# The last unit of a graph-attention kernel: its four batches grouped 3 + 1 instead of 2 + 2

## The chip, the cores and the metric

The kernel runs on one Trainium2 chip, as one program on all 8 cores, each with a share of the batches of its own and without any exchange between them. The metric is the time on the device, in microseconds, of the slowest core.

## The reference

Each of 128 batches has 128 rows x of 384 numbers and a 128 x 128 adjacency matrix `adj` of zeros and ones. Two layers follow each other, and in each

- `m_left = h W_left^T` and `m_right = h W_right^T` ("sides" below);
- `u_left = h m_left^T / sqrt(384)`, `u_right` likewise ("scores"); above and on the diagonal the left score counts, below it the right one, each times the matching entry of `adj`;
- `attention = exp(u) * adj`, divided by its row sums;
- `h_lin = h W_lin^T + b` ("linear") and `ctx = attention h_lin` ("context");
- `h = relu(layer_norm(ctx) * a + b)`.

The output is `layernorm(x + h)` over the 384 columns, in float32.

## The kernel before

A core has 16 batches, worked on four at a time; one layer for one quad of batches is a *unit*, and there are 8 units. Unit 7, `LAST`, is layer 1 for the last quad; the diff touches only this unit and the work of unit 6 (called `v` there) that is interleaved with it.

**Number format.** Every product is made from a high part rounded to float32r and a low rest, in three matmuls: high x high, high x low, low x high (`three_passes`, lines 441 to 444). So each result that leaves PSUM is taken twice: ScalarE copies the high part out (`sides_high`, `linear_high`, `attention_high`) and VectorE subtracts it for the low part (`sides_low`, `attention_low`; for `linear` it is GpSimd's `linear_low`, and in the last unit for batches 2 and 3 VectorE's `linear_low_last`).

**TensorE.** `sides(u, k)` multiplies a 128 x 128 weight block with the h of all batches in its group: 9 matmuls (3 chunks of the 384 inputs, three passes each), 512 columns wide in an ordinary unit. In the last unit the quad is cut by `halves` into two groups of two batches, so there are 12 sides of 256 columns: 0 to 5 for batches 0 and 1, 6 to 11 for batches 2 and 3. `linear(u, b)` is 9 matmuls of 384 columns, `scores(u, b)` 9 of 256, `context(u, b)` 3 of 386 or 384. `soft_parts` says which batches go through one softmax together; in the last unit it is {0, 1}, {2}, {3}.

**PSUM.** Sides and linears share a ring of four banks, in the order `RING_ORDER_LAST`. A matmul group waits until VectorE has taken what stood in its bank four places earlier (`wait_bank`). Batch 3's scores reuse batch 0's place, and contexts alternate between two banks.

**What sets the order.** Nothing is reordered at run time: each engine works through a list written out by hand, and semaphores are its only waits. The lists of the last unit begin at lines 588 (TensorE), 772 (ScalarE), 1089 (VectorE) and 1273 (GpSimd). `norm_parts` treats the four batches of the last unit one at a time: VectorE's `layer_stats` and `layer_moments`, GpSimd's `deviation` (a power), VectorE's `layer_den`, `layer_scale`; then batches 0 and 1 go over ScalarE and GpSimd (`normalise`, `scale_a`, `shift_b`, `relu_out`, `add_residual`) and batches 2 and 3 over VectorE (`scale_a`, `affine`, `add_residual`). The output norm follows (`output_stats`, `output_moments`, GpSimd's `output_rstd`, then `end_norm` on ScalarE or, for batch 3, on VectorE), and a store for each batch.

Of the kernel before, what the change touches and what calls it, by code (L numbers as in the profile page):

```python
# [26 lines left out]
QB = 4  # L27


def gnn_attention_resnorm_kernel(nc, x_nat, x0_t, x_t, adj_pair, w0_blocks, w1_side, w_lin_t, rows, cols, out):  # L30
# [6 lines left out]
    HC = H // P  # L37
# [21 lines left out]
    LAST = NU - 1  # L59
# [16 lines left out]
    def halves(u):  # L76
        return [range(0, 2), range(2, 4)] if u == LAST else [range(QB)]

    def soft_parts(u):
        return [range(0, 2), range(2, 3), range(3, 4)] if u == LAST else [range(QB)]  # L80
# [21 lines left out]
    def groups(u):  # L102
# [4 lines left out]
    RING_ORDER_LAST = ([("g", k) for k in range(0, 6)]  # L107
                       + [("l", 0), ("l", 1)]
                       + [("g", k) for k in range(6, 10)]
                       + [("l", 2)]  # L110
                       + [("g", k) for k in range(10, 12)]
                       + [("l", 3)])
# [28 lines left out]
    with ctx:  # L141
# [298 lines left out]
        def _(pe):  # L440
# [147 lines left out]
            u, v = LAST, LAST - 1  # L588
# [12 lines left out]
            scores(u, 1)  # L601
            linear(u, 1)
            sides(u, 6)
            sides(u, 7)
            context(u, 0)
            sides(u, 8)
            context(u, 1)
            sides(u, 9)
            linear(u, 2)
            sides(u, 10)  # L610
            sides(u, 11)
            scores(u, 2, range(HC - 1))
            scores(u, 3, range(HC - 1))
            scores(u, 2, range(HC - 1, HC))
            scores(u, 3, range(HC - 1, HC))
            linear(u, 3)
            context(u, 2)
# [3 lines left out]
        def _(act):  # L621
# [153 lines left out]
            sides_high(u, 0)  # L775
            sides_high(u, 1)
            take_context(v, 2)
            sides_high(u, 2)
            take_context(v, 3)
            output_norm(v - 1, [1])  # L780
            sides_high(u, 3)
            output_norm(v - 1, [2])
            sides_high(u, 4)
            output_norm(v - 1, [3])
            sides_high(u, 5)
            normalise(v, 1)
            linear_high(u, 0)
            normalise(v, 2)
            normalise(v, 3)
            exponentials(u, 0)  # L790
            linear_high(u, 1)
            attention_high(u, 0)
            sides_high(u, 6)
            sides_high(u, 7)
            sides_high(u, 8)
            sides_high(u, 9)
            normalise(u, 0)
            normalise(u, 1)
            sides_high(u, 10)
            sides_high(u, 11)  # L800
            linear_high(u, 2)
            relu_out(0)
            exponentials(u, 1)
            exponentials(u, 2)
            relu_out(1)
            attention_high(u, 1)
            attention_high(u, 2)
            linear_high(u, 3)
            output_norm(v, [0])
            output_norm(v, [1])  # L810
            output_norm(v, [2])
# [6 lines left out]
        def _(dve):  # L818
# [271 lines left out]
            layer_stats(v, 0)  # L1090
            layer_stats(v, 1)
            layer_moments(v, 0)
            sides_low(u, 0)
            sides_low(u, 1)
            layer_stats(v, 2)
            layer_den(v, 0)
            scale_a(v, [0])
            layer_scale(v, 0)
            layer_stats(v, 3)
            sides_low(u, 2)  # L1100
            layer_bias(v, 0)
# [3 lines left out]
            sides_low(u, 3)  # L1105
            sides_low(u, 4)
            sides_low(u, 5)
            linear_sum(u, 0)
            output_stats(v, 0)
            layer_den(v, 1)  # L1110
            layer_scale(v, 1)
            layer_bias(v, 1)
            select_scores(u, 0)
            mask_scores(u, 0)
            linear_sum(u, 1)
            attention(u, 0)
            add_residual(v, [1])
            attention_low(u, 0)
            sides_low(u, 6)
            output_stats(v, 1)  # L1120
            sides_low(u, 7)
            add_residual(v, [2])
            layer_stats(u, 0)
            output_stats(v, 2)
            layer_moments(u, 0)
            layer_stats(u, 1)
            layer_moments(u, 1)
            layer_den(u, 0)
            layer_scale(u, 0)
            layer_bias(u, 0)  # L1130
            sides_low(u, 8)
            layer_den(u, 1)
            add_residual(v, [3])
            layer_scale(u, 1)
            layer_bias(u, 1)
            sides_low(u, 9)
            output_stats(v, 3)
            output_moments(v, 0)
            sides_low(u, 10)
            linear_sum(u, 2)  # L1140
            sides_low(u, 11)
            linear_low_last(2)
            select_scores(u, 1)
            select_scores(u, 2)
            mask_scores(u, 1)
            mask_scores(u, 2)
            attention(u, 1)
            output_bias(v, 0)
            attention(u, 2)
            output_stats(u, 0)  # L1150
            attention_low(u, 1)
            attention_low(u, 2)
            output_moments(u, 0)
            linear_low_last(3)
            layer_stats(u, 2)
            output_stats(u, 1)
            layer_moments(u, 2)
            layer_stats(u, 3)
            scale_a(u, [2])
            layer_den(u, 2)  # L1160
            layer_moments(u, 3)
            output_moments(u, 1)
            layer_scale(u, 2)
            scale_a(u, [3])
            affine(u, [2])
            output_bias(u, 0)
            layer_den(u, 3)
            add_residual(u, [2])
            layer_scale(u, 3)
            output_bias(u, 1)  # L1170
            output_stats(u, 2)
# [9 lines left out]
        def _(pool):  # L1181
# [107 lines left out]
            output_rstd(v, 0)  # L1289
            shift_b(u, 1)  # L1290
# [48 lines left out]
```

## Time and profile before

| | us |
|---|---|
| median of 3 runs | 223.57 |
| lowest, highest of the runs | 223.35, 248.23 |
| the profiled execution's own time | 223.7 |
| its span on the slowest core (core 4) | 221.6 |
| spans of the 8 cores | 219.8 to 221.6 |
| mean granted clock of the cores | 0.981 to 0.987 |

The span runs from a core's first to its last instruction; 2.1 us of the execution's time lie around it. All rows below are of core 4. PE stands for TensorE's matmuls, PEld for its weight loads, DVE for VectorE, ACT for ScalarE, POOL for GpSimd. The duration that a row gives for a matmul is longer than the time that it holds the engine, as the matmuls are pipelined; what a matmul costs in a stream is read from one start to the next.

### The profile page before, as it was taken

The numbers are of one execution on the slowest core, as the hardware profiler recorded it, in microseconds if no ns is written. First come the engines' busy times: TensorE is split into PE (matmuls) and PEld (weight loads), VectorE is DVE, ScalarE is ACT, GpSimd is POOL, SyncE is SP. The second block draws the span as 40 slices with busy tenths as digits, with TensorE's granted clock in tenths as the row PEclk, the third lists the DMA queues.
The fourth block names the chain that finished last, engine by engine and source line by source line (L and its number), as shares of the span: only waits on it lengthen the run. The fifth ranks groups of instructions, "written<-read, shape, count | busy, mean of one in ns | idle before, by whom it ended". The sixth has DMA issues, their size and how long they took to land.

```text
span 221.6 us, 3323 instructions; the slowest of 8 cores (219.8 to 221.6 us)
## 1 busy us (share of the span) xinstructions
PE 208.8 (94%) x1171; PEld 186.3 (84%) x1171; DVE 159.6 (72%) x357; ACT 112.1 (51%) x208; POOL 105.8 (48%) x117
## 2 busy tenths in 40 slices
PE   7899999999999999999999999999999999999920
PEld 2588998899888998899888997899888998999910
DVE  0657765469643886469689974759679986999994
ACT  2557544540548325540578218780468227762761
POOL 2008447253273713263239691264139754397931
PEclk9999999999999999999999999999999999999995
DMA  5996950200134003340223000900130035120033
GB/s 146 280 308 215 282 169 0 95 4 0 49 77 163 1 4 79 71 133 0 53 67 121 1 0 13 271 2 0 47 78 21 0 82 207 57 88 0 0 142 142
DMA packets 11264, 19.22 MB, mean 87 GB/s; under 512 B 1776, under 2 KB 8816, under 8 KB 11248
## 3 DMA queue, kind: packets, MB, share of 16 engines
q1 hardware_dynamic: 10960, 18.62, 27.7%
q10 hardware_dynamic: 288, 0.39, 0.6%
q8 instruction: 9, 0.15, 0.3%
q14 instruction: 7, 0.06, 0.1%
HBM read 12.72 MB, written 3.15 MB: 72 GB/s over the span
## 4 chain that ended last, share of the span: by engine, by line
PE 77%; DVE 13%; issue 3%; ACT 2%; DMA 2%; POOLq 0%; POOL 0%; DVEq 0%; ACTq 0%
PE ps_r L444 18%; PE ps_r L442 18%; PE ps_r L443 18%; PE ps_u L442 4%; PE ps_u L443 4%; PE ps_u L444 4%; PE ps_c L546 2%; DMA z_t<-w_blocks 2%; PE ps_c L548 2%; PE ps_c L547 2%; DVE stat_o L989 2%; DVE y L981 1%; DVE y L967 1%; DVE lin L853 1%; PE ps_r L487 1%
## 5 line engine op out<-in xcount | busy, mean ns | idle before, releaser
L842 DVE TENSOR_TENSOR g_lo<-ps_r,g_hi 128x512 fp32r<-128x512 f32 (+1 forms) x54 | 33.5, 628 | 33.9 <-ACT g_hi L662 33.8
L444 PE MATMUL ps_r<-h_hi,ws_lo 128*128 128x512 f32 (+1 forms) x156 | 57.2, 367 | 0.0
L442 PE MATMUL ps_r<-h_hi,ws_hi 128*128 128x512 f32 (+1 forms) x156 | 57.1, 366 | 0.0
L443 PE MATMUL ps_r<-h_lo,ws_hi 128*128 128x512 f32 (+1 forms) x156 | 56.9, 365 | 0.0
L1189 POOL TENSOR_TENSOR lin_lo<-lin,lin_hi 128x384 fp32r<-128x384 f32 x30 | 29.1, 982 | 51.6 <-ACT lin_hi L672 51.6
L662 ACT ACTIVATE g_hi<-ps_r 128x512 fp32r<-128x512 f32 (+1 forms) x54 | 29.2, 547 | 28.3 <-PE ps_r L444 25.1
L1184 POOL TENSOR_TENSOR h_lo<-h,h_hi 128x512 fp32r<-128x512 f32 x21 | 29.3, 1406 | 21.0 <-ACT h_hi L631 21.0
L444 PEld LDWEIGHTS ps_r<-h_hi,ws_lo 128*128 128x128 f32 x156 | 29.3, 188 | 5.0
L672 ACT ACTIVATE lin_hi<-lin 128x384 fp32r<-128x384 f32 x31 | 15.5, 523 | 35.7 <-DVE lin L853 35.7
L443 PEld LDWEIGHTS ps_r<-h_lo,ws_hi 128*128 128x128 f32 x156 | 29.3, 188 | 4.2
L442 PEld LDWEIGHTS ps_r<-h_hi,ws_hi 128*128 128x128 f32 x156 | 29.3, 188 | 3.9
L442 PE MATMUL ps_r<-wl_hi,h_hi 128*128 128x384 f32 x96 | 32.3, 337 | 0.0
L444 PE MATMUL ps_r<-wl_hi,h_lo 128*128 128x384 f32 x96 | 32.2, 336 | 0.0
L443 PE MATMUL ps_r<-wl_lo,h_hi 128*128 128x384 f32 x96 | 32.2, 336 | 0.0
L442 PE MATMUL ps_u<-g_hi,h_hi 128*128 128x256 f32 x96 | 26.8, 280 | 0.0
L443 PE MATMUL ps_u<-g_lo,h_hi 128*128 128x256 f32 x96 | 26.6, 277 | 0.0
L444 PE MATMUL ps_u<-g_hi,h_lo 128*128 128x256 f32 x96 | 26.5, 276 | 0.0
L442 PEld LDWEIGHTS ps_u<-g_hi,h_hi 128*128 128x128 f32 x96 | 18.0, 188 | 0.4 <-DVE g_lo L842 0.4
L442 PEld LDWEIGHTS ps_r<-wl_hi,h_hi 128*128 128x128 f32 x96 | 18.0, 188 | 0.4 <-DVE wl_lo L834 0.3
L443 PEld LDWEIGHTS ps_r<-wl_lo,h_hi 128*128 128x128 f32 x96 | 18.0, 188 | 0.1
L444 PEld LDWEIGHTS ps_u<-g_hi,h_lo 128*128 128x128 f32 x96 | 18.0, 188 | 0.0
L443 PEld LDWEIGHTS ps_u<-g_lo,h_hi 128*128 128x128 f32 x96 | 18.0, 188 | 0.0
(103 smaller groups left out, 355.8 us busy)
## 6 DMA issues: line engine op xcount, KB each, us to landing
h<-z_t SPq DMA_DIRECT2D x64, 48.0 KB, 1.9
h<-x_t SPq DMA_DIRECT2D x3, 768.0 KB, 8.3
x_res<-x_nat SPq DMA_DIRECT2D x3, 768.0 KB, 6.9
out<-y SPq DMA_DIRECT2D x2, 768.0 KB, 4.2
y<-w_lin_t SPq DMA_DIRECT2D x2, 576.0 KB, 7.4
masks<-adj_pair SPq DMA_DIRECT2D x4, 256.0 KB, 3.7
adj_nat<-adj_pair SPq DMA_DIRECT2D x4, 256.0 KB, 5.3
h<-x_t SPq DMA_DIRECT2D x3, 256.0 KB, 5.6
```

What stands on the lines that cost most here:

```text
L442: pe.matmul(out_ap, a_hi, b_hi, start=first, stop=False)
L443: pe.matmul(out_ap, a_hi, b_lo, start=False, stop=False)
L444: return pe.matmul(out_ap, a_lo, b_hi, start=False, stop=last)
L546: pe.matmul(o, ps[0], lins[0], start=True, stop=False)
L547: pe.matmul(o[:, 0:H], ps[0], lins[1], start=False, stop=False)
L548: pe.matmul(o, ps[1], lins[0], start=False, stop=True).then_inc(ctx_done, 1)
L662: nc.scalar.activation(g_hi[:, m, bs.start:bs.stop, side * S:(side + 1) * S], group_bank(u, k, bs), ACT.Copy).then_inc(g_hi_done, 1)
L672: nc.scalar.activation(lin_hi[u % 2][:, b, 0:H], lin_sum(u, b), ACT.Copy).then_inc(lin_hi_done, 1)
L842: nc.vector.tensor_tensor(g_lo[at], group_bank(u, k, bs), g_hi[at].bitcast(fp32), ALU.subtract).then_inc(g_lo_done, 1)
L989: nc.vector.bn_stats(stat_o[u % 2][:, b, 0:6], y[u % 2][:, b, 0:H]).then_inc(stats_o_done, 1)
L1184: nc.gpsimd.tensor_tensor(split_chunk(h_lo, u, c), h32_chunk(u, c), split_chunk(h_hi, u, c).bitcast(fp32), ALU.subtract).then_inc(h_lo_don ...
L1189: nc.gpsimd.tensor_tensor(lin_lo[u % 2][:, b, :], lin32[:, b, :], lin_hi[u % 2][:, b, 0:H].bitcast(fp32), ALU.subtract).then_inc(lin_lo_do ...
```

## The change

The last unit is cut into batches 0 to 2 and batch 3. Sides 0 to 5 become 384 columns wide and sides 6 to 11 128 columns; batches 0, 1 and 2 go through one softmax, and batch 3 through another, where there were three. The ring's order and the four lists follow: TensorE does `scores(2)`, `linear(1)` and `linear(2)` ahead of sides 6 to 11, and `context(2)` ahead of the last chunk of `scores(3)`; the other lists are arranged anew around that. The number of side matmuls (108), their columns in all, and all linears, scores and contexts stay as they are; the store queue's list is not touched. In the diff, VectorE's and ScalarE's lists are cut to what the prediction speaks of.

```diff
     def halves(u):
-        return [range(0, 2), range(2, 4)] if u == LAST else [range(QB)]
+        return [range(0, 3), range(3, 4)] if u == LAST else [range(QB)]
 
     def soft_parts(u):
-        return [range(0, 2), range(2, 3), range(3, 4)] if u == LAST else [range(QB)]
+        return halves(u)
...
-    RING_ORDER_LAST = ([("g", k) for k in range(0, 6)]
-                       + [("l", 0), ("l", 1)]
-                       + [("g", k) for k in range(6, 10)]
-                       + [("l", 2)]
-                       + [("g", k) for k in range(10, 12)]
-                       + [("l", 3)])
+    RING_ORDER_LAST = ([("g", k) for k in range(0, 6)] + [("l", b) for b in range(3)]
+                       + [("g", k) for k in range(6, 12)] + [("l", 3)])
...
             linear(u, 0)
             scores(u, 0)
             scores(u, 1)
+            scores(u, 2)
             linear(u, 1)
+            linear(u, 2)
             sides(u, 6)
             sides(u, 7)
             context(u, 0)
             sides(u, 8)
+            sides(u, 9)
             context(u, 1)
-            sides(u, 9)
-            linear(u, 2)
             sides(u, 10)
             sides(u, 11)
-            scores(u, 2, range(HC - 1))
             scores(u, 3, range(HC - 1))
-            scores(u, 2, range(HC - 1, HC))
+            context(u, 2)
             scores(u, 3, range(HC - 1, HC))
             linear(u, 3)
-            context(u, 2)
             context(u, 3)
...  (ScalarE, its end)
             normalise(u, 0)
+            sides_high(u, 11)
             normalise(u, 1)
-            sides_high(u, 10)
-            sides_high(u, 11)
-            linear_high(u, 2)
+            exponentials(u, 1)
             relu_out(0)
-            exponentials(u, 1)
-            exponentials(u, 2)
-            relu_out(1)
+            linear_high(u, 3)
             attention_high(u, 1)
-            attention_high(u, 2)
-            linear_high(u, 3)
             output_norm(v, [0])
             output_norm(v, [1])
+            relu_out(1)
             output_norm(v, [2])
             output_norm(v, [3])
             end_norm(0)
...  (VectorE, its end)
-            select_scores(u, 1)
-            select_scores(u, 2)
+            layer_stats(u, 2)
             mask_scores(u, 1)
-            mask_scores(u, 2)
+            layer_moments(u, 2)
+            scale_a(u, [2])
+            output_bias(v, 0)
             attention(u, 1)
-            output_bias(v, 0)
-            attention(u, 2)
+            linear_low_last(3)
+            layer_den(u, 2)
+            attention_low(u, 1)
+            layer_scale(u, 2)
+            affine(u, [2])
+            layer_stats(u, 3)
+            add_residual(u, [2])
             output_stats(u, 0)
-            attention_low(u, 1)
-            attention_low(u, 2)
+            layer_moments(u, 3)
             output_moments(u, 0)
-            linear_low_last(3)
-            layer_stats(u, 2)
             output_stats(u, 1)
-            layer_moments(u, 2)
-            layer_stats(u, 3)
-            scale_a(u, [2])
-            layer_den(u, 2)
-            layer_moments(u, 3)
+            scale_a(u, [3])
             output_moments(u, 1)
-            layer_scale(u, 2)
-            scale_a(u, [3])
-            affine(u, [2])
+            layer_den(u, 3)
             output_bias(u, 0)
-            layer_den(u, 3)
-            add_residual(u, [2])
             layer_scale(u, 3)
+            output_stats(u, 2)
             output_bias(u, 1)
-            output_stats(u, 2)
             affine(u, [3])
             output_moments(u, 2)
             add_residual(u, [3])
...  (GpSimd)
             scale_a(v, 1)
-            linear_low(u, 0)
             shift_b(v, 1)
             scale_a(v, 2)
             shift_b(v, 2)
-            linear_low(u, 1)
+            linear_low(u, 0)
             scale_a(v, 3)
             shift_b(v, 3)
+            linear_low(u, 1)
             deviation(u, 0)
             deviation(u, 1)
             scale_a(u, 0)
             shift_b(u, 0)
+            output_rstd(v, 0)
+            deviation(u, 2)
             scale_a(u, 1)
-            output_rstd(v, 0)
             shift_b(u, 1)
             add_residual(0)
             add_residual(1)
+            deviation(u, 3)
             output_rstd(u, 0)
-            deviation(u, 2)
-            deviation(u, 3)
             output_rstd(u, 1)
```

## Rows read from the trace of the kernel before

**Rows 1.** The page, section 1: busy us of each engine, share, instructions.
```profile
PE 208.8 (94%) x1171; PEld 186.3 (84%) x1171; DVE 159.6 (72%) x357; ACT 112.1 (51%) x208; POOL 105.8 (48%) x117
```

**Rows 2.** Two stretches: length; busy us of PE, PEld, DVE, ACT, POOL; clock; DMA.
```profile
191.20:211.84 20.64, 20.43 (x142) 19.05 (x140) 19.39 (x62) 12.13 (x30) 16.97 (x19) 1.00 0.11 39
211.84:221.60 9.76, 0.00 (x1) 0.00 (x0) 6.51 (x25) 3.21 (x5) 2.71 (x5) 0.68 0.43 161
```

**Rows 3.** Matmuls in order of time: start us, us; `linear(0)` to `scores(0)`, `sides(6)` to `context(0)`.
```profile
191.21 0.34 PE L442 MATMUL ps_r<-wl_hi,h_hi 128*128 128x384 f32 x1
...
192.80 0.28 PE L442 MATMUL ps_u<-g_hi,h_hi 128*128 128x256 f32 x1
...
196.41 0.28 PE L442 MATMUL ps_r<-h_hi,ws_hi 128*128 128x256 f32 x1
...
198.54 0.34 PE L553 MATMUL ps_c<-lin_hi,p_hi 128*128 128x386 f32 x1
```

**Rows 4.** Matmuls of an ordinary unit's sides, 512 columns: first and sixth in a stream.
```profile
156.71 0.39 PE L442 MATMUL ps_r<-h_hi,ws_hi 128*128 128x512 f32 x1
...
157.85 0.39 PE L444 MATMUL ps_r<-h_hi,ws_lo 128*128 128x512 f32 x1
```

**Rows 5.** Weight loads in order of time, two that follow a wait, each with its successor.
```profile
186.87 0.19 PEld L546 LDWEIGHTS ps_c<-lin_hi,p_hi 128*128 128x128 f32 x1 [0.35 <-ACT y L702]
186.97 0.19 PEld L547 LDWEIGHTS ps_c<-lin_lo,p_hi 128*128 128x128 f32 x1
...
211.22 0.19 PEld L558 LDWEIGHTS ps_c<-lin_lo,p_hi 128*128 128x128 f32 x1 [0.38 <-DVE lin_lo L859]
211.33 0.19 PEld L560 LDWEIGHTS ps_c<-lin_hi,p_lo 128*128 128x128 f32 x1
```

**Rows 6.** Matmuls around TensorE's stalls in the last unit, in order of time.
```profile
184.19 0.34 PE L558 MATMUL ps_c<-lin_lo,p_hi 128*128 128x384 f32 x1
184.69 0.45 PE L560 MATMUL ps_c<-lin_hi,p_lo 128*128 128x386 f32 x1 [0.16 <-DVE p_lo L891]
...
186.44 0.28 PE L444 MATMUL ps_r<-h_hi,ws_lo 128*128 128x256 f32 x1
186.90 0.41 PE L546 MATMUL ps_c<-lin_hi,p_hi 128*128 128x386 f32 x1 [0.17 <-ACT y L702]
...
209.67 0.34 PE L513 MATMUL ps_r<-bias_lo,row_mean 128*128 128x384 f32 x1
...
211.50 0.34 PE L560 MATMUL ps_c<-lin_hi,p_lo 128*128 128x386 f32 x1
```

**Rows 7.** ScalarE in order of time: batch 2's and 3's `attention_high`, then `linear_high(3)`.
```profile
209.50 0.60 ACT L690 ACTIVATE p_hi<-ps_u 128x128 fp32r<-128x128 f32 x2
210.04 0.49 ACT L672 ACTIVATE lin_hi<-ps_r 128x384 fp32r<-128x384 f32 x1
```

**Rows 8.** VectorE and GpSimd behind the last context, in order of time.
```profile
211.56 0.54 DVE L989 BATCH_NORM_STATS2 stat_o<-y 128x6 f32<-128x384 f32 x1
...
212.62 0.60 DVE L959 SCALAR_TENSOR_TENSOR ps_c<-ps_c,mv,row_tab 128x384 f32<-128x384 f32 x1
...
215.78 0.61 DVE L967 SCALAR_TENSOR_TENSOR ps_c<-ps_c,k_ln,row_tab 128x384 f32<-128x384 f32 x1
...
218.08 0.55 POOL L1206 TENSOR_TENSOR rstd_o<-mv_o,exponents 128x1 f32<-128x1 f32 x1 [0.98 <-DVE mv_o L998]
...
218.67 0.48 DVE L1011 TENSOR_SCALAR y<-y,mv_o,rstd_o 128x384 f32<-128x384 f32 x1 [0.67 <-POOL rstd_o L1206]
```

**Rows 9.** Context 1's last matmul, and GpSimd's residual adds of batches 0 and 1.
```profile
200.82 0.34 PE L560 MATMUL ps_c<-lin_hi,p_lo 128*128 128x386 f32 x1
...
208.55 2.00 POOL L1223 TENSOR_TENSOR y<-y,h 128x384 f32<-128x384 f32 x2
```

**Rows 10.** VectorE's element-wise passes over PSUM: one of 512 columns, one of 128.
```profile
183.94 0.69 DVE L891 TENSOR_TENSOR p_lo<-ps_u,p_hi 128x512 fp32r<-128x512 f32 x1 [0.73 <-ACT p_hi L690]
...
209.50 0.29 DVE L883 TENSOR_TENSOR ps_u<-ps_u,masks 128x128 f32<-128x128 f32 x1
```

More of the change, by code:

```diff
@@ L775, in _ @@
             sides_high(u, 0)
+            output_norm(v - 1, [1])
             sides_high(u, 1)
+            sides_high(u, 2)
             take_context(v, 2)
-            sides_high(u, 2)
             take_context(v, 3)
-            output_norm(v - 1, [1])
+            normalise(v, 1)
             sides_high(u, 3)
             output_norm(v - 1, [2])
+            output_norm(v - 1, [3])
             sides_high(u, 4)
-            output_norm(v - 1, [3])
             sides_high(u, 5)
-            normalise(v, 1)
-            linear_high(u, 0)
             normalise(v, 2)
             normalise(v, 3)
+            linear_high(u, 0)
             exponentials(u, 0)
+            attention_high(u, 0)
             linear_high(u, 1)
-            attention_high(u, 0)
             sides_high(u, 6)
@@ L795, in _ @@
             sides_high(u, 8)
+            linear_high(u, 2)
             sides_high(u, 9)
+            sides_high(u, 10)
             normalise(u, 0)
+            sides_high(u, 11)
             normalise(u, 1)
-            sides_high(u, 10)
-            sides_high(u, 11)
-            linear_high(u, 2)
+            exponentials(u, 1)
             relu_out(0)
-            exponentials(u, 1)
-            exponentials(u, 2)
-            relu_out(1)
+            linear_high(u, 3)
             attention_high(u, 1)
-            attention_high(u, 2)
-            linear_high(u, 3)
             output_norm(v, [0])
             output_norm(v, [1])
+            relu_out(1)
             output_norm(v, [2])
@@ L1090, in _ @@
             layer_stats(v, 0)
+            sides_low(u, 0)
             layer_stats(v, 1)
             layer_moments(v, 0)
-            sides_low(u, 0)
             sides_low(u, 1)
             layer_stats(v, 2)
+            sides_low(u, 2)
             layer_den(v, 0)
+            layer_scale(v, 0)
             scale_a(v, [0])
-            layer_scale(v, 0)
+            layer_bias(v, 0)
             layer_stats(v, 3)
-            sides_low(u, 2)
-            layer_bias(v, 0)
             affine(v, [0])
@@ L1105, in _ @@
             sides_low(u, 3)
+            layer_den(v, 1)
+            layer_scale(v, 1)
             sides_low(u, 4)
             sides_low(u, 5)
+            layer_bias(v, 1)
+            add_residual(v, [1])
             linear_sum(u, 0)
             output_stats(v, 0)
-            layer_den(v, 1)
-            layer_scale(v, 1)
-            layer_bias(v, 1)
+            output_stats(v, 1)
             select_scores(u, 0)
+            add_residual(v, [2])
             mask_scores(u, 0)
+            output_stats(v, 2)
@@ L1115, in _ @@
             linear_sum(u, 1)
             attention(u, 0)
-            add_residual(v, [1])
+            add_residual(v, [3])
             attention_low(u, 0)
+            linear_sum(u, 2)
             sides_low(u, 6)
-            output_stats(v, 1)
+            layer_stats(u, 0)
+            layer_moments(u, 0)
             sides_low(u, 7)
[L1122 to L1125, printed above, removed]
+            sides_low(u, 8)
@@ L1126, in _ @@
+            layer_den(u, 0)
             layer_stats(u, 1)
+            layer_scale(u, 0)
             layer_moments(u, 1)
-            layer_den(u, 0)
-            layer_scale(u, 0)
             layer_bias(u, 0)
-            sides_low(u, 8)
+            sides_low(u, 9)
+            sides_low(u, 10)
+            linear_low_last(2)
+            sides_low(u, 11)
+            output_stats(v, 3)
             layer_den(u, 1)
-            add_residual(v, [3])
             layer_scale(u, 1)
+            output_moments(v, 0)
@@ L1135, in _ @@
+            select_scores(u, 1)
             layer_bias(u, 1)
[L1136 to L1142, printed above, removed]
-            select_scores(u, 1)
-            select_scores(u, 2)
+            layer_stats(u, 2)
             mask_scores(u, 1)
-            mask_scores(u, 2)
+            layer_moments(u, 2)
+            scale_a(u, [2])
```

## The prediction

> **What bounds the kernel now.** I read the page first: TensorE is busy for 94% of the span, far ahead of VectorE's 72% [rows 1]. An average says little about one unit, so I then cut the last unit into stretches. From 191.20 to 211.84 us TensorE is busy for 20.43 of 20.64 us, but VectorE for 19.39 too; from 211.84 us on TensorE has nothing left, and VectorE and GpSimd work off what hangs on the last contexts, until the end of the span at 221.6 [rows 2]. So the end is set by two things in a row: how long TensorE needs for its list, and how long the tail behind the last context is. The change touches both, and nothing before 181.8 us.
>
> For TensorE I looked in the list of its matmuls not at durations but at the distance between starts. Nine matmuls of 384 columns (`linear(0)`) take 192.80 - 191.21 = 1.59 us, 0.1767 each; the eighteen of 256 columns in sides 6 and 7 take 198.54 - 196.41 = 2.13 us, 0.1183 each [rows 3]; five steps of 512 columns take 1.14 us, 0.228 each [rows 4]. Between 256 and 384 columns this is proportional to the columns, at 0.46 ns each, with nothing fixed beside it.
>
> **Term 1, the width of the sides.** Before: 108 matmuls at 0.1183 = 12.78 us. After: 54 of 384 columns at 0.1767 = 9.54 us, and 54 of 128 columns, a width that no row shows. By columns alone one would cost 0.059 us, 3.2 us for the 54, and the change would be neutral. But each matmul also needs its own 128 x 128 weight block, which is loaded beside the matmul before it. Where a wait has left a load without cover, the next load starts 0.10 us (186.87 to 186.97) and 0.11 us (211.22 to 211.33) later [rows 5]. A load therefore holds the loader for some 0.105 us. Under 256 columns (0.118) that fits; under 128 columns (0.059) it does not, and the stream should run at the pace of the loads. The lower end for this mechanism is 0.105, the upper end 0.118 (the pace at which loads and 256 columns are seen to run together). I take 0.11, between the two rows: 54 x 0.11 = 5.94, in sum 9.54 + 5.94 - 12.78 = **+2.7 us** (+2.4 and +3.1 at the ends). Outside it the ends are 0.059 (no cost, rival B) and the 0.228 to 0.236 us of a matmul four times as wide (rival A).
>
> A rule stands against this reading in part. The Trainium skill, "TensorE: Matmul & The Clock Gate", section on the back-to-back issue gap, gives about 81 ns for each matmul in a stream of loads and matmuls at 128 columns, and 131 ns at 512. The trace shows 228 ns at 512 columns, so I do not use that pair; with 81 ns, as an estimate, term 1 would be +1.1 us instead of +2.7.
>
> **Term 2, TensorE's stalls.** Two early ones go. `context(v, 0)` waits for the low attention of unit 6: 0.50 us between starts where 0.18 is the pace, 0.32 lost; `context(v, 2)` waits for its bank: 0.46 instead of 0.12, 0.34 lost [rows 6]. In the new list sides 0 to 2 stand ahead of these and are 0.53 us longer each (9 x (0.1767 - 0.1183)), which covers both: -0.66 us. At the end, six steps from 209.67 to 211.50 take 1.83 us where 1.06 is the pace, 0.77 lost. There the new list is worse: ScalarE's `attention_high(u, 1)` now stands behind `linear_high(u, 3)`, which cannot start before `linear(3)` is done. So TensorE stands still for about the 0.49 us of that copy and the 0.30 of the next [rows 7], plus 0.2 for the pipe's drain and the hand-overs, and then up to 0.3 for `linear_low_last(3)` and `attention_low(u, 1)`: some 1.3 us, +0.5. The single softmax of three batches is new too. It has `linear(1)`, `linear(2)` and sides 6 and 7 as cover: 2 x 1.59 + 18 x 0.11 = 5.2 us, against two instructions of ScalarE and four of VectorE at some 0.56 us (384 columns, between the 0.69 and 0.29 of [rows 10]), 3.4 us in all. What stands between them on VectorE (`add_residual`, `output_stats`, `linear_sum`) adds some 1.5; it fits, barely. Sum: **-0.2 us**, with -0.7 and +0.6 as ends, as the cover of the new softmax is thin.
>
> **Term 3, the tail.** One expects a shorter tail, since `context(2)` comes a whole `linear(3)` earlier. Counting VectorE's passes over 384 columns from `layer_stats(u, 3)` to the end does not bear this out. Before there are ten: `layer_stats(3)`, `scale_a` and `affine` of 2 and 3, `add_residual` and `output_stats` of 2 and 3, `end_norm`. After there are ten again: `scale_a(2)` and `affine(2)` have left, and `output_stats` of batches 0 and 1 have come in, since their contexts are later. The difference is 2 x 0.54 - 0.60 - 0.61 [rows 8]: **-0.1 us**. The end itself stays: GpSimd's power 0.55, VectorE's last pass 0.48, the store.
>
> ScalarE and GpSimd only move steps. Each ScalarE pass is shorter than the TensorE group beside it; GpSimd is free for 3.7 us of 20.6 [rows 2], so its moved `linear_low` steps cost nothing as long as contexts 0 and 1 start 4 us later, as they now do. If they were not in time, the contexts would wait. The store queue keeps its order and starts each store with the norm that it waits for.
>
> **Sum:** +2.7 - 0.2 - 0.1 = +2.4 us. The profiled execution took 223.7 us and would take 226.1; it lies 0.13 us over the median of the runs, so I forecast **226.0 us**, 1.1% slower.
>
> **Rival A, 128 columns run at a quarter of the rate: 232.7 us.** The price is 54 x 0.236 = 12.74 us (four times 0.059, about the 0.228 of a 512-column matmul [rows 4]) instead of 5.94, +9.5 in term 1 and +9.2 in all. It decides from 0.148 us per matmul on, where the sum passes 2%. The place is sides 6 to 11 alone. For it speaks that no matmul in this trace is narrower than 256 columns, so nothing shows that the rate holds there; against it, that from 256 columns up the rate is the same. [...]
>
> **Rival B, the loads stay hidden: 223.1 us.** If two loads can be under way at once (a load's row lasts 0.19 us, and they do overlap [rows 5]), narrow matmuls go by columns and term 1 is zero. VectorE, nearly as full as TensorE, then gains the instructions that the joint softmax saves: four passes of 0.42 + 0.29 + 0.29 become 0.56 + 0.29, -0.6 us, while the sides' 12 x 0.42 become 6 x 0.56 + 6 x 0.29, +0.1. Against it speaks the 0.10 to 0.11 us from load to load.
>
> **Rival C, GpSimd's path of batches 0 and 1 ends last: 227.2 us.** From context 1's last matmul at 200.82 to the end of the second residual add at 210.55 it takes 9.7 us [rows 9]. In the new list TensorE has between these contexts and the end of context 3 only sides 10 and 11 (2.0), `scores(3)` (1.0), `context(2)` (0.5), `linear(3)` (1.9), the stall (1.3) and `context(3)` (0.5), 7.2 us. So `add_residual(1)` ends 2.5 us behind context 3, while VectorE comes to `output_stats(u, 1)` after some 1.8 us, with `scale_a(3)` queued behind it, and on GpSimd `deviation(u, 3)` stands behind that add. From 1.8 us on each us of lateness is one of the end; with the chain behind it I put +1.2 on the forecast.
>
> **Chances and numbers.** Forecast 54% (224.7 to 227.2), A 17% (231.5 to 234), B 17% (222.6 to 224.6), C 12% (226.5 to 228.5). The range 223.2 to 229.0 takes in the forecast, C and most of B, and leaves out A and 3% of B. Two per cent, 4.5 us, is about what a measurement of this kernel can tell from no change: slower by more than that (over 228.0) are A and a quarter of C, 0.20; faster by that much (under 219.1) nothing here gives, 0.02; within it 0.78.
>
> **What would show it.** In the new trace: starts of the 128-column matmuls 0.105 to 0.118 us apart (0.059 is B, over 0.2 is A), and their loads back to back; sides 6 to 11 in some 6 us; no stall at `context(v, 0)` and `context(v, 2)`; about 1.3 us lost around `context(3)`, behind `linear_high(3)`; from the last context to the last VectorE pass the 7.3 us of now (211.84 to 219.15 [rows 2, 8]), and no wait of VectorE for GpSimd ahead of `output_stats(1)` (if there is one, C). The forecast is wrong if a pace other than the loads' rules the narrow stream, or if `context(0)` waits for the joint softmax.

## The result, and the profile after

The kernel with the 3 + 1 grouping takes 225.58 us (median of 6 runs, 224.76 to 226.61); the kernel before, run beside it, takes 223.5. The ratio is 1.0094 with a 95% interval of [1.0069, 1.0118], so the change costs 2.1 us (1.5 to 2.6), within 2% of no change. The profiled execution took 224.76 us, its slowest core (core 5) has a span of 223.0, and all rows of after below are of that core.

The page of after, section 1, busy us of each engine (share of the span, instructions), answers to [rows 1]:

```profile
PE 209.8 (94%) x1171; PEld 188.3 (84%) x1171; DVE 159.8 (72%) x353; ACT 111.5 (50%) x206; POOL 108.1 (48%) x117
```

Averages hardly move: TensorE has 1.0 us more and VectorE four instructions fewer. The stretches tell more. Columns as in [rows 2]: the first is the last unit from `linear(0)` on, the second the narrow sides with the two contexts among them, the third the tail.

```profile
191.00:213.70 22.70, 21.47 (x150) 20.44 (x148) 18.38 (x61) 11.74 (x28) 15.61 (x18) 1.00 0.10 35
200.46:207.49 7.03, 7.03 (x61) 7.03 (x61) 4.80 (x19) 3.19 (x9) 1.98 (x3) 1.00 0.00 0
213.70:223.00 9.30, 0.00 (x0) 0.00 (x0) 6.23 (x22) 3.14 (x5) 3.72 (x7) 0.54 0.45 169
```

From 200.46 to 207.49 the loader is busy for all of 7.03 us, as are the matmuls, and the granted clock is 1.00, the level of 2.4 GHz. In the first stretch TensorE has idle time that it did not have before: 21.47 of 22.70 us are busy, where it was 20.43 of 20.64 [rows 2].

TensorE's matmuls of after in order of time (start us, us, engine, line, tile): the first wide side, the start of `context(v, 0)`, two narrow sides up to `context(0)`, and the end of the list.

```profile
181.02 0.34 PE L438 MATMUL ps_r<-h_hi,ws_hi 128*128 128x384 f32 x1
...
184.15 0.34 PE L549 MATMUL ps_c<-lin_hi,p_hi 128*128 128x386 f32 x1
...
185.21 0.34 PE L438 MATMUL ps_r<-h_hi,ws_hi 128*128 128x384 f32 x1
...
200.46 0.22 PE L438 MATMUL ps_r<-h_hi,ws_hi 128*128 128x128 f32 x1
200.51 0.28 PE L439 MATMUL ps_r<-h_lo,ws_hi 128*128 128x128 f32 x1
...
202.30 0.28 PE L440 MATMUL ps_r<-h_hi,ws_lo 128*128 128x128 f32 x1
202.41 0.40 PE L549 MATMUL ps_c<-lin_hi,p_hi 128*128 128x386 f32 x1
202.64 0.34 PE L554 MATMUL ps_c<-lin_lo,p_hi 128*128 128x384 f32 x1
...
210.87 0.34 PE L509 MATMUL ps_r<-bias_lo,row_mean 128*128 128x384 f32 x1
212.00 0.41 PE L549 MATMUL ps_c<-lin_hi,p_hi 128*128 128x386 f32 x1 [0.80 <-ACT p_hi L685]
212.38 0.44 PE L554 MATMUL ps_c<-lin_lo,p_hi 128*128 128x384 f32 x1
213.25 0.44 PE L556 MATMUL ps_c<-lin_hi,p_lo 128*128 128x386 f32 x1 [0.43 <-DVE p_lo L884]
```

Four readings. Two wide sides take 184.15 - 181.02 = 3.13 us, 0.174 a matmul. `context(v, 0)` and `context(v, 1)`, six matmuls from 184.15 to 185.21, run at 0.177 us each: no stall. The narrow stream takes (202.30 - 200.51) / 16 = 0.112 us a matmul, and `context(0)` behind it starts without a wait. The end of the list is slow: three steps, from the last start of `linear(3)` at 210.87 to that of `context(3)` at 213.25, take 2.38 us, where three at pace are 0.53.

The accounting of the unit, each time read from start to start:

| us | before | after | difference |
|---|---|---|---|
| the 12 sides | 12.73 | 9.38 + 5.86 | +2.5 |
| first side to the last start of `context(3)` | 29.64 | 32.23 | +2.6 |
| of this, all that isn't sides | 16.91 | 16.99 | +0.1 |
| last start of `context(3)` to the end of VectorE's last pass | 7.65 | 7.46 | -0.2 |
| sum | 37.29 | 39.69 | +2.4 |

The other cores agree: this sum is 37.27 to 37.29 us on the eight cores of before and 39.69 to 39.71 on those of after. The profiled core of after reached its first side of unit 7 at 181.02 us and that of before at 181.86, which lies ahead of all that the change touches; so the two spans differ by 1.4 us only, while the unit has 2.4 more. Below, "the unit" is this stretch, from the first side of unit 7 to the end of VectorE's last pass.

### The profile page after: what moved, and what is told of

Same layout as the page of the kernel before. It is cut to its first block, busy times and chain, and to the rows that moved or that the text cites. A ratio compares the mean times of both kernels' runs of the same rounds, so it can differ in the third digit from the quotient of the medians.

```text
span 223.0 us, 3316 instructions; the slowest of 8 cores (222.3 to 223.0 us)
## 1 busy us (share of the span) xinstructions
PE 209.8 (94%) x1171; PEld 188.3 (84%) x1171; DVE 159.8 (72%) x353; ACT 111.5 (50%) x206; POOL 108.1 (48%) x117
## 4 chain that ended last, share of the span: by engine, by line
PE 91%; DMA 3%; DVE 2%; issue 1%; ACT 1%; POOLq 0%; POOL 0%; SPq 0%
PE ps_r L440 22%; PE ps_r L439 22%; PE ps_r L438 22%; PE ps_u L438 5%; PE ps_u L439 5%; PE ps_u L440 5%; DMA h<-x_t 3%; PE ps_c L542 2%; PE ps_c L544 2%; PE ps_c L543 2%; PE ps_r L483 1%; DVE stat_o L982 1%; DVE ps_c L960 1%; PE ps_c L549 0%; DVE den L916 0%
## 5 line engine op out<-in xcount | busy, mean ns | idle before, releaser
L440 PE MATMUL ps_r<-h_hi,ws_lo 128*128 128x512 f32 (+2 forms) x156 | 58.1, 372 | 0.0
L439 PE MATMUL ps_r<-h_lo,ws_hi 128*128 128x512 f32 (+2 forms) x156 | 57.9, 371 | 0.0
L438 PE MATMUL ps_r<-h_hi,ws_hi 128*128 128x512 f32 (+2 forms) x156 | 57.9, 371 | 0.0
L835 DVE TENSOR_TENSOR g_lo<-ps_r,g_hi 128x512 fp32r<-128x512 f32 (+2 forms) x54 | 33.6, 629 | 33.1 <-ACT g_hi L657 33.0
L1178 POOL TENSOR_TENSOR lin_lo<-lin,lin_hi 128x384 fp32r<-128x384 f32 x30 | 30.2, 1020 | 49.6 <-ACT lin_hi L667 49.6
L657 ACT ACTIVATE g_hi<-ps_r 128x512 fp32r<-128x512 f32 (+2 forms) x54 | 29.1, 547 | 26.8 <-PE ps_r L440 24.4
L1189 POOL TENSOR_TENSOR sd<-mv,exponents 128x2 f32<-128x2 f32 (+2 forms) x14 | 10.7, 767 | 16.6 <-DVE mv L902 16.6
```

The lines of the kernel that those rows point to most:

```text
L438: pe.matmul(out_ap, a_hi, b_hi, start=first, stop=False)
L439: pe.matmul(out_ap, a_hi, b_lo, start=False, stop=False)
L440: return pe.matmul(out_ap, a_lo, b_hi, start=False, stop=last)
L657: nc.scalar.activation(g_hi[:, m, bs.start:bs.stop, side * S:(side + 1) * S], group_bank(u, k, bs), ACT.Copy).then_inc(g_hi_done, 1)
L835: nc.vector.tensor_tensor(g_lo[at], group_bank(u, k, bs), g_hi[at].bitcast(fp32), ALU.subtract).then_inc(g_lo_done, 1)
L1178: nc.gpsimd.tensor_tensor(lin_lo[u % 2][:, b, :], lin32[:, b, :], lin_hi[u % 2][:, b, 0:H].bitcast(fp32), ALU.subtract).then_inc(lin_lo_do ...
```

## The experiments

Two theories stood against each other for the sides: in the forecast's, a narrow matmul costs what its weight load costs, about 0.11 us whatever its width; in the rival's, its time goes with its columns, at a rate that is half the one of wide matmuls (0.112 us at 128 columns). For the late stall the prediction blamed ScalarE's order; the rival was VectorE's list.

**e1_pad256.** After, with sides 6 to 11 computed 256 columns wide.

```diff
                     o = group_bank(u, k, bs)
+                    if u == LAST and half == 1:
+                        cols = slice(2 * S, 4 * S)
+                        o = group_bank(u, k, range(2, 4))
```

> The changed kernel, with sides 6 to 11 computed 256 columns wide (batches 2 and 3) instead of 128; the columns of batch 2 are not read by anyone. Theory (each narrow matmul waits for its weight load): the 54 matmuls go from 0.112 us to 0.118 us apart, +0.3 us on the changed kernel's 225.6, so 225.9 us. Rival (narrow matmuls are slow by their columns or by a format with more passes, 0.112 us being a rate of 0.87 ns a column): twice the columns take twice the time, +6.0 us, 231.6 us.

It took 226.47 us, ratio 1.0133 [1.0089, 1.0177]. The matmuls of the narrow sides in that run, 15 steps apart:

```profile
201.00 0.28 PE L438 MATMUL ps_r<-h_hi,ws_hi 128*128 128x256 f32 x1
...
202.76 0.28 PE L438 MATMUL ps_r<-h_hi,ws_hi 128*128 128x256 f32 x1
```

That is 0.117 us each. Twice the columns cost 0.005 us a matmul: the columns of batch 2 come almost free, and the rival falls. The unit has 40.04 to 40.05 us on the eight cores, 0.35 more than in after, near the 0.3 expected.

**e2_half64.** After, with sides 6 to 11 only 64 columns wide.

```diff
                     o = group_bank(u, k, bs)
+                    if u == LAST and half == 1:
+                        cols = slice(3 * S, 3 * S + S // 2)
+                        o = ps_r[:, ring_place(u, "g", k) % RING, 3, 0:S // 2]
```

> The changed kernel, with sides 6 to 11 computed for only the first 64 of batch 3's 128 columns (half of that work is left out, the other half of the columns holds old numbers). Theory (loads set the pace): starts stay 0.11 us apart and the time stays at 225.6 us. Rival (0.87 ns a column): 0.056 us apart, -3.0 us, 222.6 us.

It took 229.45 us, ratio 1.0253 [1.0176, 1.0330]: neither theory had a slower kernel with less work. The matmuls of 64 columns on its slowest core (core 7), an early and a late stretch of 16 steps each:

```profile
201.77 0.27 PE L439 MATMUL ps_r<-h_lo,ws_hi 128*128 128x64 f32 x1
...
203.55 0.28 PE L440 MATMUL ps_r<-h_hi,ws_lo 128*128 128x64 f32 x1
...
207.40 0.40 PE L439 MATMUL ps_r<-h_lo,ws_hi 128*128 128x64 f32 x1
...
210.81 0.40 PE L440 MATMUL ps_r<-h_hi,ws_lo 128*128 128x64 f32 x1
```

The early stretch has 0.111 us a matmul: half the columns of after, the same pace. On the pace the theory of loads holds and the rival falls a second time. The late stretch has 0.213 us. The stretches of that core, columns as in [rows 2], show what changed between them:

```profile
200.00:206.20 6.20, 6.20 (x50) 6.20 (x49) 4.98 (x15) 2.56 (x7) 3.08 (x4) 1.00 0.00 0
206.20:211.00 4.80, 4.80 (x23) 4.80 (x23) 1.85 (x8) 1.12 (x3) 1.31 (x2) 0.50 0.00 0
```

TensorE is busy throughout, but its granted clock fell from 1.00 to 0.50, from 2.4 to 1.2 GHz, after sides 6 to 9 had gone by at 64 columns a load, with contexts among them. So the miss in the time is the clock's, not the load's. The cores of two other executions of this run bear it out: those whose mean clock stayed at 0.984 or 0.985 have spans of 222.3 to 223.4 us, where after's profiled execution has 222.3 to 223.0, and those with a mean clock of 0.963 to 0.972 have 225.1 to 228.1 us. Why the clock fell here and not in after stays open.

**e3_split.** The kernel before, with each matmul of sides 6 to 11 done as two of 128 columns. Nothing else of the change is in it: this is its suspected cost alone, for 108 matmuls.

```diff
-                for c in range(HC):
-                    o = group_bank(u, k, bs)
...
+                parts = [range(2, 3), range(3, 4)] if u == LAST and half == 1 else [bs]
+                for part in parts:
+                    cols = slice(part.start * S, part.stop * S)
+                    for c in range(HC):
+                        o = group_bank(u, k, part)
...
```

> The kernel before, in its own order, with each of the 54 matmuls of sides 6 to 11 issued as two of 128 columns (batch 2, then batch 3), so 108 narrow matmuls with a load each. Theory (0.1115 us for each, by the load): 108 x 0.1115 - 54 x 0.1183 = +5.65 us on TensorE, 229 us, and sides 6 to 11 take 12.0 us instead of 6.4. Rival (what cost time in the changed kernel is its new order, not the narrow matmul itself): the columns in all are the same, so TensorE's time stays and the kernel is at 223.5 us.

It took 229.04 us, ratio 1.0235 [1.0189, 1.0281]. Its matmuls, from the first of sides 6 to the first of `context(0)`, 36 steps:

```profile
197.12 0.22 PE L442 MATMUL ps_r<-h_hi,ws_hi 128*128 128x128 f32 x1
...
201.09 0.39 PE L556 MATMUL ps_c<-lin_hi,p_hi 128*128 128x386 f32 x1
```

That is 0.110 us each, where one of 256 columns takes 0.118 [rows 3]. The 108 narrow ones take some 11.9 us instead of the 6.4 of 54 wide ones, and the kernel is 5.2 us slower by the clock, as is the unit in the trace (a median of 42.48 us over the cores instead of 37.28). The price of a narrow side is shown without the rest of the change.

**e4_high_first.** After, with batch 3's `attention_high` ahead of `linear_high` on ScalarE.

```diff
-            linear_high(u, 3)
             attention_high(u, 1)
+            linear_high(u, 3)
```

> The changed kernel, with ScalarE's attention_high(1) ahead of linear_high(3). Theory of the prediction (TensorE's stall ahead of context 3 is there because attention_high stands behind linear_high): the stall from the last matmul of linear(3) to the first of context 3 falls by 0.3 to 0.5 us, from 1.13 us between starts. Rival (VectorE's own list delays the softmax of batch 3: attention(1) stands behind scale_a(2)): attention_high starts only 0.1 to 0.2 us earlier, linear_high(3) goes behind it and TensorE's stall stays within 0.2 us of what it was.

One run took 226.14 us. ScalarE's two copies and TensorE's end of the list in it:

```profile
212.88 0.28 ACT L685 ACTIVATE p_hi<-ps_u 128x128 fp32r<-128x128 f32 x1 [0.32 <-DVE ps_u L876]
213.06 0.48 ACT L667 ACTIVATE lin_hi<-ps_r 128x384 fp32r<-128x384 f32 x1
```

```profile
212.27 0.34 PE L509 MATMUL ps_r<-bias_lo,row_mean 128*128 128x384 f32 x1
213.69 0.41 PE L549 MATMUL ps_c<-lin_hi,p_hi 128*128 128x386 f32 x1 [1.07 <-ACT lin_hi L667]
```

The gap ahead of `context(3)` grew, from 212.00 - 210.87 = 1.13 to 1.42 us. ScalarE now waits 0.32 us for VectorE's `attention` (L876) and so does `linear_high` behind it. VectorE's rows of after, with what ended an idle time in brackets, show why that pass is late, and what comes behind it:

```profile
210.55 0.63 DVE L952 SCALAR_TENSOR_TENSOR ps_c<-ps_c,mv,row_tab 128x384 f32<-128x384 f32 x1
...
211.15 0.29 DVE L876 TENSOR_TENSOR ps_u<-ps_u,masks 128x128 f32<-128x128 f32 x1
211.76 0.56 DVE L852 TENSOR_TENSOR lin_lo<-ps_r,lin_hi 128x384 fp32r<-128x384 f32 x1 [0.32 <-ACT lin_hi L667]
212.24 0.75 DVE L916 SCALAR_TENSOR_TENSOR den<-sd,eps_s 128x1 f32<-128x1 f32 x1
212.92 0.28 DVE L884 TENSOR_TENSOR p_lo<-ps_u,p_hi 128x128 fp32r<-128x128 f32 x1
```

`attention` stands behind `scale_a(2)` (L952, 0.63 us), and `attention_low` (L884) behind `layer_den(2)` (L916), which takes 0.75 us for 128 x 1 numbers. The last start of `context(3)` is at 214.66 us in e4, 2.39 behind that of `linear(3)`, as in after: `layer_den(2)` begins later there and takes 0.35 us only, but ends at 214.40 us, together with GpSimd's pass beside it (213.53 to 214.39). e5 moves both of VectorE's passes forward, and e8 changes `layer_den` itself.

**e5_softmax_first.** After, with e4's order on ScalarE, and on VectorE batch 3's softmax ahead of batch 2's `scale_a`, and `attention_low` ahead of `layer_den(2)`.

```diff
             select_scores(u, 1)
+            mask_scores(u, 1)
             layer_bias(u, 1)
             layer_stats(u, 2)
-            mask_scores(u, 1)
             layer_moments(u, 2)
+            attention(u, 1)
             scale_a(u, [2])
             output_bias(v, 0)
-            attention(u, 1)
             linear_low_last(3)
-            layer_den(u, 2)
             attention_low(u, 1)
+            layer_den(u, 2)
             layer_scale(u, 2)
```

> The changed kernel, with batch 3's softmax ahead of batch 2's layer norm on VectorE (mask_scores ahead of layer_bias and layer_stats(2), attention ahead of scale_a(2), attention_low ahead of layer_den(2)) and attention_high ahead of linear_high(3) on ScalarE. Theory (VectorE's list makes TensorE wait around context 3, and a layer_den that takes 0.75 us beside a GpSimd pass instead of 0.15 adds to it): of the 1.85 us lost around context 3 some 0.7 to 1.0 go, and the end comes 0.4 to 0.8 us earlier, 224.8 to 225.2 us. Rival (the tail's work on VectorE sets the end, whenever context 3 comes): context 3 is earlier but the end stays, 225.6 us.

It took 225.66 us, ratio 1.0091 [1.0061, 1.0122]: no gain. Its last matmuls, the end of `linear(3)` and of `context(3)`:

```profile
211.79 0.34 PE L509 MATMUL ps_r<-bias_lo,row_mean 128*128 128x384 f32 x1
...
214.04 0.36 PE L556 MATMUL ps_c<-lin_hi,p_lo 128*128 128x386 f32 x1
```

2.25 us lie between them instead of 2.38, and from 211.79 to the end of VectorE's last pass it is 10.03 us, where after has 220.71 - 210.87 = 9.84. In this run `attention_high` stands behind ScalarE's `relu_out` (212.32 us, 0.53 behind the last start of `linear(3)`), and on VectorE another small step now lies beside a pass of GpSimd (212.35 to 213.22 us), `output_bias(v, 0)`:

```profile
212.73 0.51 DVE L998 SCALAR_TENSOR_TENSOR nb_o<-mv_o,rstd_o 128x4 f32<-128x4 f32 x1
```

In after it took 0.15 us; here it ends with that pass, and `linear_low_last(3)` starts behind it, at 213.16. What was put off on VectorE comes in the tail, which is 7.78 us instead of 7.46. The order alone gives nothing back.

**e6_short_stats.** After, with `output_stats` of batches 0 and 1 over 128 of their 384 columns.

```diff
-                nc.vector.bn_stats(stat_o[u % 2][:, b, 0:6], y[u % 2][:, b, 0:H])...
+                w = P if u == LAST and b in POOL_RES else H
+                nc.vector.bn_stats(stat_o[u % 2][:, b, 0:6], y[u % 2][:, b, 0:w])...
```

> The changed kernel, with output_stats of batches 0 and 1 of the last unit over 128 of the 384 columns (two thirds of these two sums are left out, so the norm of these batches is another). Theory (VectorE's passes stand one behind another in the tail): each pass is 0.25 to 0.3 us shorter and the end comes about 0.5 us earlier, 225.1 us. Rival (batch 3's own chain, with GpSimd's powers in it, sets the end): nothing, 225.6 us.

It took 225.37 us, ratio 1.0082 [1.0056, 1.0108]. VectorE's rows of the two shortened passes and of the last one:

```profile
215.67 0.28 DVE L983 BATCH_NORM_STATS2 stat_o<-y 128x6 f32<-128x128 f32 x1
...
216.10 0.25 DVE L983 BATCH_NORM_STATS2 stat_o<-y 128x6 f32<-128x128 f32 x1
...
220.75 0.48 DVE L1005 TENSOR_SCALAR y<-y,mv_o,rstd_o 128x384 f32<-128x384 f32 x1 [0.66 <-POOL rstd_o L1196]
```

The last start of `context(3)` is at 214.16 in this run, so the tail is 221.23 - 214.16 = 7.07 us instead of 7.46. The two passes are 0.28 and 0.25 us, about 0.5 less in all than at 0.52 each, and the tail is 0.4 shorter, on all eight cores (7.06 to 7.08 us, where after has 7.46 or 7.47): it is VectorE's queue. By the clock the 0.4 us can't be told from after.

**e7_before_early.** The kernel before, with sides 3 moved ahead of `context(v, 2)` and the other lists to match: the early stall taken out without any narrow side.

```diff
             sides(u, 2)
-            context(v, 2)
             sides(u, 3)
+            context(v, 2)
             context(v, 3)
```

> The kernel before, widths and softmaxes as they were, with sides(3) ahead of context(v, 2) on TensorE and the two other lists to match, so that context(v, 2) finds its bank free. Theory (the early stalls of the old order are lost time that the new order of the change got back): TensorE ends 0.3 to 0.4 us earlier and the kernel takes 223.2 us, 0.15% less, which may not stand out of the noise; in the trace the gap of 0.46 us at context(v, 2) is gone. Rival (VectorE is as full as TensorE there): the time moves to a later wait, 223.5 us.

It took 223.36 us, ratio 0.9988 [0.9970, 1.0007]. The last matmul of sides 3 and the first of `context(v, 2)`:

```profile
188.40 0.28 PE L444 MATMUL ps_r<-h_hi,ws_lo 128*128 128x256 f32 x1
188.51 0.34 PE L546 MATMUL ps_c<-lin_hi,p_hi 128*128 128x386 f32 x1
```

They stand 0.11 us apart where they stood 0.46 apart [rows 6]; the stall is gone. From `context(v, 0)` to the last start of `context(3)` the list takes 27.26 us instead of 27.52. The 0.26 us come through to the end: the unit has 36.83 to 37.03 us on the eight cores, a median of 37.02, instead of 37.27 to 37.29. By the clock alone they can't be told from nothing, as the interval allows 0.7 us less as well as 0.2 more.

**e8_one_input.** After, with three small steps of the last unit, `layer_den`, `layer_bias` and `output_bias`, written as a `tensor_scalar` whose second operand is a scalar per partition, in place of a `scalar_tensor_tensor` with two tensors. The one of `layer_den`:

```diff
-                nc.vector.scalar_tensor_tensor(den[n][:, part], sd[n][:, part], DDOF, eps_s[n][:, part],
-                                               ALU.mult, ALU.add).then_inc(den_done, 1)
+                if u == LAST:
+                    nc.vector.tensor_scalar(den[n][:, part], sd[n][:, part], DDOF, eps_s[n][:, part],
+                                            ALU.mult, ALU.add).then_inc(den_done, 1)
...
```

> The changed kernel, same order, with layer_den, layer_bias and output_bias of the last unit written as tensor_scalar (one tensor and one scalar column from SBUF) instead of scalar_tensor_tensor (two tensors from SBUF); the sums are the same. Theory (a VectorE instruction with two inputs from SBUF stands still until the GpSimd pass beside it is over): layer_den(2) takes 0.15 instead of 0.75 us, attention_low(1) and context 3 come 0.5 to 0.6 us earlier, and the end 0.2 to 0.6 us earlier, 225.0 to 225.4 us. Rival (that layer_den waits for something else, its own inputs for instance): it stays at 0.7 us, and so does the time, 225.6 us.

It took 225.50 us, ratio 1.0079 [1.0051, 1.0107]. What stood against it in after is GpSimd's pass beside `layer_den(2)`:

```profile
212.12 0.86 POOL L1205 TENSOR_TENSOR y<-y,row_tab 128x384 f32<-128x384 f32 x1
212.94 1.82 POOL L1212 TENSOR_TENSOR y<-y,h 128x384 f32<-128x384 f32 x2
```

In after VectorE's step ran from 212.24 to 212.99 and GpSimd's from 212.12 to 212.98: they end together. In e8 the same pass of GpSimd lies beside the new form, first GpSimd's row and then VectorE's:

```profile
213.54 0.86 POOL L1217 TENSOR_TENSOR y<-y,row_tab 128x384 f32<-128x384 f32 x1
```

```profile
213.66 0.20 DVE L917 TENSOR_SCALAR den<-sd,eps_s 128x1 f32<-128x1 f32 x1
```

0.20 us instead of 0.75, with GpSimd's pass as long as before. That the two-tensor form is slow by itself, whatever runs beside it, is excluded by after's own trace, where `layer_den` of an earlier batch has no pass of GpSimd beside it:

```profile
204.67 0.15 DVE L916 SCALAR_TENSOR_TENSOR den<-sd,eps_s 128x1 f32<-128x1 f32 x1
```

TensorE's end of the list in e8:

```profile
212.28 0.34 PE L509 MATMUL ps_r<-bias_lo,row_mean 128*128 128x384 f32 x1
...
214.11 0.44 PE L556 MATMUL ps_c<-lin_hi,p_lo 128*128 128x386 f32 x1
```

1.83 us instead of 2.38, and from 212.28 to the end of VectorE's last pass at 221.66 it is 9.38 us instead of 9.84. The unit is shorter by 0.5 us on all eight cores (39.21 to 39.23 us instead of 39.69 to 39.71); the clock's interval lies over that of after almost whole, so by the clock it isn't shown.

**e9_before_both.** The kernel before with e7's order and e8's form, as the version that might beat it; its edits are those two.

> The kernel before (256 columns, three softmaxes), with sides(3) ahead of context(v, 2) as in the run before this one, and with the same three instructions as tensor_scalar. Theory: the layer_bias of batch 1 that takes 0.91 us beside a GpSimd pass takes 0.15, which together with the early stall gives 0.3 to 1.0 us: 222.6 to 223.3 us, the fastest of all here. Rival (TensorE is as full as VectorE there, so VectorE's 0.76 us are covered): 223.4 us, as the run with the early stall alone.

It took 223.74 us, ratio 1.0014 [0.9987, 1.0040]: no gain. `layer_bias(1)` took 0.21 us beside GpSimd's pass, where the two-tensor form took 0.91 in the kernel before:

```profile
204.11 0.21 DVE L942 TENSOR_SCALAR nb_ln<-mv,k_ln 128x1 f32<-128x1 f32 x1
```

The list up to the last start of `linear(3)` did become shorter, 27.41 us from the first side on (the median of the cores) instead of 27.81, but `context(3)` gave 0.2 to 0.6 us of that back and the tail another 0.2 (7.83 instead of 7.64), so that the unit has a median of 37.27 us, as before. Ahead of the last `attention` stands `output_bias(v, 0)`, a step of unit 6 which the edit leaves in the two-tensor form. In the kernel before it took 0.37 us beside a pass of GpSimd; here it comes earlier in that pass and takes 0.51 to 0.94 us. This is its row on the slowest core (core 6), where GpSimd's pass runs from 209.05 to 210.06:

```profile
209.14 0.94 DVE L1017 SCALAR_TENSOR_TENSOR nb_o<-mv_o,rstd_o 128x4 f32<-128x4 f32 x1
```

That this step is what took the gain back is read from the traces; no run changed it alone. No version that was run is shown to beat the kernel before.

## Why the prediction was right, and where not

The forecast was 226.0 us, +2.4; measured were +2.1 by the clock and +2.4 in the unit. The mechanism of the cost is as forecast; that the sum fits so closely is in part luck, as term 1 came out 0.2 us lower, the early part of term 2 0.35 lower and its late part 0.55 higher than forecast.

**Term 1, +2.7, measured +2.5.** Right, with its reason. The pace was taken at 0.11 us from two loads that follow a wait [rows 5], and is 0.112. e1, e2 and e3 show that it does not depend on the columns up to 256: 0.111 at 64, 0.112 at 128, 0.117 at 256. The loads themselves stand back to back in after, as the weight loads (PEld) of two neighbours show, 0.11 us apart:

```profile
204.00 0.19 PEld L439 LDWEIGHTS ps_r<-h_lo,ws_hi 128*128 128x128 f32 x1
204.11 0.19 PEld L440 LDWEIGHTS ps_r<-h_hi,ws_lo 128*128 128x128 f32 x1
```

The 0.2 us that are missing: the wide sides took 9.38 us rather than 9.54 and the narrow ones 5.86 rather than 5.94, while the 108 matmuls before took 12.73 rather than 12.78. Of each of the three narrow stretches the first matmul holds the engine for 0.05 to 0.06 us only (200.46 to 200.51), and the first one behind the stretch for as much longer (202.41 to 202.64, where 0.18 is the pace), which the accounting has among what isn't sides. Every matmul here has a load of its own, so no run parts the cost of the load from a fixed cost of each matmul; but these first matmuls, and the 0.03 us of one of 64 columns in e2 (201.74 to 201.77), speak against a fixed 0.11 us. The Trainium skill, "TensorE: Matmul & The Clock Gate", gives in its section on LDWEIGHTS the time of a load as P/1.2 ns, P being its columns, which makes 107 ns for 128 columns, as an estimate; the trace's 111 to 112 ns are near it. The Trainium skill gives 81 ns a matmul on the same page, in the section on the back-to-back issue gap, which the prediction weighed; this trace has 112 ns with these operands, and the measurement decides.

**Term 2, -0.2, measured +0.1: two sizes missed, in opposite directions.** The early part was put at -0.66 and came to about -1.0. The two stalls that it named are gone. It had not counted a third, of 0.23 us, at `context(0)` of the kernel before, whose third matmul started 0.41 us behind the second where 0.18 is the pace. These are its matmuls, of the kernel before:

```profile
198.71 0.34 PE L558 MATMUL ps_c<-lin_lo,p_hi 128*128 128x384 f32 x1
199.12 0.45 PE L560 MATMUL ps_c<-lin_hi,p_lo 128*128 128x386 f32 x1
199.40 0.28 PE L442 MATMUL ps_r<-h_hi,ws_hi 128*128 128x256 f32 x1
```

The step behind each of the three stalls was slow too, by 0.07 to 0.10 us (199.12 to 199.40 is one), 0.27 in all; the first steps behind the narrow stretches take 0.17 of that back. In e7 a stall of 0.34 us was taken out, the list became 0.26 shorter, and the whole 0.26 came through to the end of the unit.

The late part was put at 1.3 us lost and came to 2.38 - 0.53 = 1.85; against the 0.77 lost before, that is +1.1 instead of +0.5. The step that failed is "up to 0.3 for `linear_low_last(3)` and `attention_low(u, 1)`". Up to the first matmul of `context(3)` the loss is 1.13 - 0.18 = 0.95 us, as the copies and hand-overs of the prediction's sum make it (0.49 + 0.30 + 0.2; no row had shown the 0.2, and the trace leaves 0.16 for it). From there on it is 213.25 - 212.00 - 0.35 = 0.90 instead of 0.3, because `layer_den(2)` stands between the two steps in VectorE's list and was held to the end of GpSimd's `shift_b`. e8 changed the form of that step and of two others of its kind, and 0.55 us went: its trace has 0.20 us for `layer_den(2)` and a loss of 1.83 - 0.53 = 1.30, the size forecast. The prediction also said where the loss comes from: `attention_high` behind `linear_high`. That order is in the trace, but e4 turned it around, and the first matmul of `context(3)` came 0.29 us later: it needs both copies, and with the one first the other is later. The time to the last start stayed as it was (2.39 us), as the end of GpSimd's pass set it in both. As a cause that can be edited away by ScalarE's order it falls.

**Term 3, -0.1, measured -0.2.** Right: the tail is VectorE's queue of passes (e6), as many before as after. `context(2)` done earlier shortened nothing.

**The new joint softmax** fits under its cover, as said: `context(0)` starts at 202.41, one pace behind the last narrow matmul at 202.30.

**The rivals.** A, a quarter of the rate from 0.148 us a matmul on, is refuted by 0.112, and e1 and e2 refute any rate that goes with the columns between 64 and 256. B, hidden loads, needed 0.059. C, GpSimd's path of batches 0 and 1, was near: its second `add_residual` ends at 212.94 + 1.82 = 214.76 us, and VectorE comes to `output_stats(1)` only at 215.46, without a wait:

```profile
215.46 0.52 DVE L982 BATCH_NORM_STATS2 stat_o<-y 128x6 f32<-128x384 f32 x1
```

The margin is 0.7 us.

What stays open: how much of e8's 0.5 us the kernel's time gets back. The traces of all eight cores show it, the clock does not separate it; in that execution the cores reach their first side of the unit between 180.06 and 182.45 us, which is a wider spread.

## What to carry to other kernels

When a group of matmuls is made narrower, compare its cost by columns with the distance between two neighbouring weight loads, read from the trace where a wait has uncovered a load: here it is 0.11 us, about 240 columns' worth at 0.46 ns, and whatever is narrower pays for the load. A new grouping shows its stalls at the seams, so follow there each instruction that stands between the two that TensorE waits for, also one of 128 x 1 numbers, and what runs on the other engines beside it. What a stall is worth is read at the end of the unit, on several cores: the 0.26 us that e7 took off TensorE's list arrived there whole, while in e5 and e9 what was gained in one place was lost in another, where the new order brought a small two-tensor step beside a pass of GpSimd.

## What the runs showed of the hardware

**The load runs at TensorE's clock.** In e2 the same stream of 64 columns a load has 0.111 us a matmul at a granted clock of 1.00 and 0.213 at 0.50, a ratio of 1.92.

**The clock fell in a stream that the profile shows as busy.** In e2, with 64 columns a load, the granted clock fell to the 1.2 GHz level at 206.2 us, right behind a stretch in which the profile shows TensorE as busy for 6.20 of 6.20 us, and on the core shown it stood at 0.50 until 216.4 us; the mean clock of the eight cores was 0.950 to 0.976. With 128 columns at the same pace, in after, it stayed at 1.00. So busy time in the profile does not tell what clock comes next.

**A step of 128 x 1 numbers can take as long as a whole pass of another engine.** The two-tensor form of VectorE's small steps took 0.75 us in after and 0.91 in the kernel before, until GpSimd's pass beside it was done, and 0.14 to 0.16 in the same traces with no such pass beside it; the form with one tensor and a scalar per partition took 0.20 and 0.21 beside the corresponding passes, and 0.21 in e8 where none lay beside it, so that there it is the slower form. The Trainium skill, "GPSIMD Engine Reference", says in its specifications that GpSimd and VectorE share an interface to SBUF and that VectorE's instructions with two inputs from SBUF contend for it; the runs e8 and e9 agree.
